# Layer 1 of a two-layer convolution kernel regrouped to four images per TensorE pass, and two small products of layer 2 placed elsewhere

**Profile.** One profiled execution on the slowest core, in us unless ns is written; L12 is line 12 of the kernel. 1 busy time (PEld: TensorE's weight loads), 2 busy tenths in 40 slices (PEclk: granted clock), 3 DMA queues, 4 the chain that ended last, 5 costly groups with the idle time before them and its releaser, 6 DMA issues.

```text
span 4268.4 us, 129656 instructions
## 1 busy us (share of the span) xinstructions
PE 4089.7 (96%) x49344; PEld 3153.3 (74%) x49344; DVE 2998.0 (70%) x5336; ACT 2170.3 (51%) x3270; POOL 1407.0 (33%) x1125
## 2 busy tenths in 40 slices
PE   5999999999999997999999999999999999999995
PEld 4999999999999997766666666666666666666662
DVE  7778888888888887566666666666666666666666
ACT  2555555555555553344644644654654554564554
POOL 3111111111111111444443543444443443444441
PEclk7999999999999998999999999999999999999998
DMA  1344444444444443835435535534634534544632
GB/s 42 84 121 124 125 125 125 125 124 125 125 125 125 125 125 98 192 84 129 116 89 134 126 84 122 137 87 109 144 84 115 134 91 108 137 99 98 142 83 69
DMA packets 366300, 486.27 MB, mean 114 GB/s; under 512 B 30048, under 2 KB 292448, under 8 KB 341600
## 3 DMA queue, kind: packets, MB, share of 16 engines
q1 hardware_dynamic: 362928, 484.73, 45.9%
q10 hardware_dynamic: 3248, 0.24, 0.1%
HBM read 350.65 MB, written 134.22 MB: 114 GB/s over the span
## 4 chain that ended last, share of the span: by engine, by line
PE 87%; DVE 6%; ACT 3%; issue 3%; POOL 1%; ACTq 0%; DMA 0%; DVEq 0%; SPq 0%; POOLq 0%
PE bank L853 22%; PE bank L682 19%; PE bank L837 13%; PE bank L674 11%; PE bank L667 8%; PE bank L872 5%; PE bank L890 5%; PE bank L881 4%; DVE gate L1419 1%; PE bank L842 1%; ACT t_gate L1036 1%; DVE split L1379 1%; ACT t_out L1041 1%; DVE t_out L1131 1%; ACT t_gate L1013 1%
## 5 line engine op out<-in xcount | busy, mean ns | idle before, releaser
L853 PE MATMUL bank<-split,w_hi 128*128 128x512 f32 x4608 | 1209.1, 407 | 0.0
L628 POOL TENSOR_TENSOR split<-rawc,split 64x640 fp32r<-64x640 f32 (+1 forms) x512 | 785.4, 1534 | 819.6 <-DVE split L1379 781.1
L853 PEld LDWEIGHTS bank<-split,w_hi 128*128 128x128 f32 x4608 | 833.9, 190 | 189.5 <-issue 19.5
L968 ACT ACTIVATE res<-bank 128x512 f32<-128x512 f32 x1024 | 556.2, 595 | 802.5 <-PE bank L674 802.5
L1390 DVE SCALAR_TENSOR_TENSOR gate<-bank,col_o,t_gate 64x512 f32<-64x512 f32 x512 | 380.7, 744 | 823.7 <-ACT t_gate L1013 765.9
L682 PE MATMUL bank<-t_out,res 128*64 128x68 f32 x24576 | 844.1, 225 | 2.5 <-DVE res L1205 2.5
L674 PE MATMUL bank<-t_out,res 64*128 64x134 f32 x8192 | 835.4, 281 | 3.2 <-DVE res L1187 3.2
L1013 ACT ACTIVATE t_gate<-bank,col_o 64x512 f32<-64x512 f32 x512 | 350.2, 684 | 949.3 <-PE bank L853 944.6
L682 PEld LDWEIGHTS bank<-t_out,res 128*64 128x64 f32 x24576 | 771.3, 137 | 68.3 <-DVE res L1205 2.8
L1187 DVE TENSOR_TENSOR res<-res,bank 128x512 f32<-128x512 f32 x1024 | 658.2, 684 | 197.9 <-ACT res L968 184.1
L674 PEld LDWEIGHTS bank<-t_out,res 64*128 64x128 f32 x8192 | 734.0, 187 | 3.7 <-DVE res L1187 3.6
(11 more groups left out here) (140 smaller groups left out, 3233.9 us busy)
## 6 DMA issues: line engine op xcount, KB each, us to landing
rawc<-l_out SPq DMA_DIRECT2D x192, 576.0 KB, 7.5
res<-in_x SPq DMA_DIRECT2D x256, 256.0 KB, 3.0
l_out<-res SPq DMA_DIRECT2D x256, 256.0 KB, 2.3
stage<-l_out SPq DMA_DIRECT2D x512, 128.0 KB, 2.9
res<-l_out SPq DMA_DIRECT2D x128, 512.0 KB, 6.8
out_y<-t_out SPq DMA_DIRECT2D x256, 256.0 KB, 3.1
rawc<-l_out SPq DMA_DIRECT2D x64, 544.0 KB, 7.2
stage<-in_L_conv_pw_w ACTq DMA_DIRECT2D x4, 32.0 KB, 3.2
```

What stands on the lines that cost most here:

```text
L628: pool.tensor_tensor(low, rawc[lanes, slot, half * HALF_ROWS + lo:half * HALF_ROWS + hi, :], low, ALU.subtract).then_inc(split_done, 1)
L853: mm = nc.tensor.matmul(acc[:, :], w_hi[:, t, :], window(slice(0, P), i % 2, t), start=False, stop=(t == 8), skip_group_check=True)
L968: nc.scalar.activation(z[:, par, c, :, :].rearrange("p m u -> p (m u)"), bank[(1, 5)[par] + c][:, :], ACT.Copy, scale=SLOPE).then_inc(z_sc ...
```

**Starting point.**

- median of 3 runs: 4269.52 us (4269.36 to 4279.39)
- profiled execution: 4270.2 us, span 4268.4 us
- TensorE busy: 4089.7 us (96%)
- VectorE busy: 2998.0 us (70%)
- ScalarE busy: 2170.3 us (51%)
- GpSimd busy: 1407.0 us (33%)
- chain that ended last: PE 87%, DVE 6%, ACT 3%, issue 3%
- L667, `up_rows`: 4096 matmuls of 134 columns, busy 689.2 us, mean 288 ns
- L674, `up_cols`: 8192 matmuls of 134 columns, busy 835.4 us, mean 281 ns
- L682, `down`: 24576 matmuls of 68 columns, busy 844.1 us, mean 225 ns
- L968, ScalarE, the scaled copy: 1024, 128x512, mean 595 ns
- L977, ScalarE, copy of the rows-up result: 512, mean 600 ns
- L1187, VectorE, the max: 1024, mean 684 ns
- L1205, VectorE, copy of the first down result: 512, mean 691 ns

**Task.**

```python
# layer 1
y = (x + bias).reshape(b * c, 1, h, w)
y = jnp.repeat(jnp.repeat(y, 2, axis=2), 2, axis=3)
y = _conv_same(y, up_filter)                 # 12x12
y = jnp.where(y >= 0, y, 0.2 * y) * sqrt(2)
y = _conv_same(y, dn_filter)                 # 12x12
y = y.reshape(n, 1, 128, 2, 128, 2).mean(axis=(3, 5))
...
# layer 2
y = ln2d(x, ln1_w, ln1_b)                    # mean and variance over the image
y = pw(y, pw1_w, pw1_b)
y = dwconv3(y, dw_w, dw_b)
y = simple_gate(y)
s = y.mean(axis=(2, 3), keepdims=True)
w = jax.nn.sigmoid(pw(s, sca_w, sca_b))
y = pw(y * w, pw2_w, pw2_b)
x = x + beta1 * y
y2 = ln2d(x, ln2_w, ln2_b)
y2 = simple_gate(pw(y2, pw3_w, pw3_b))
return x + beta2 * pw(y2, pw4_w, pw4_b)
```

**Patch.** A phase of layer 1 now handles four images (256 phases instead of 512 steps). Each phase first issues all of its row-tile matmuls (both up products) and then all of its column-tile matmuls (both down products); the half that adds to a bank is issued two banks after the half that starts it. The rows-up result has two banks, the columns-up result four (before: two sets of two), and the copy of the first down result moves from VectorE to ScalarE; the copy of the final result becomes one 512-column instruction for four images instead of two of 256 columns. To free bank 7, prepared matrices are copied to memory first. In layer 2 the product for the channel attention is issued inside the first convolution block of a batch instead of behind it, and the product for the bias of the second normalization behind a block instead of ahead of it; VectorE's small preparations follow the latter.

```diff
@@ -28,7 +28,6 @@
     B, C, H, W = x.shape
     assert (C, H, W) == (64, P, P) and tuple(up_filter.shape) == (TAPS, TAPS)
     IMGS = B * C
-    STEPS = IMGS // 2
...
@@ -119,10 +119,11 @@
         res_home = res[:, :]
         raw = work(res_home, "p (s m w) -> p s m w", s=2, m=4, w=W)
         biased = work(res_home, "p (s m w) -> p s m w", s=2, m=4, w=W)
-        z = work(res_home, "p (s c m u) -> p s c m u", s=2, c=2, m=2, u=UP)
         y = work(res_home, "p (s m w) -> p s m w", s=2, m=4, w=W)
-        s1 = work(res_home, "p (s m u) -> p s m u", s=2, m=2, u=UP)
-        s3 = work(res_home, "p (s k m h) -> p s k m h", s=2, k=2, m=2, h=H)
+        s1 = work(res_home, "p (s m u) -> p s m u", s=2, m=4, u=UP)
+        spare_home = gate[:, STATS_END:HALF]
+        z = work(spare_home, "p (s i c m u) -> p s i c m u", s=2, i=2, c=2, m=2, u=UP)
+        s3 = work(spare_home, "p (s i k m h) -> p s i k m h", s=2, i=2, k=2, m=2, h=H)
 
 
...
@@ -278,7 +279,9 @@
 
         def tap_staged(t):
 
-            return t_gate2[:, t // 4, t % 4 * P:t % 4 * P + P] if t < 8 else tap_bank(t)
+            return t_gate2[:, t // 4, t % 4 * P:t % 4 * P + P] if t < 8 else gate2[:, 0, 0:P]
+
+        mats = gate2[:, 0, :]
 
         LATE = 2 * UNITS_PER
 
@@ -286,25 +289,26 @@
 
             return stage[:, v // 2, v % 2 * N:(v % 2 + 1) * N]
 
-        def each_step(eng, step, lags, beside=None):
-
+        LAGS = 5
+        START = 2 * STAGES
+
+        def each_phase(eng, phase, beside=None):
 
             def live(g):
-                return [0 <= g - lag < STEPS for lag in range(lags)]
-            for g in range(8):
-                step(g, g // 2, g % 4, live(g))
-            plain = LATE // 2 if beside else STEPS // 4
-            with eng.Fori(2, plain) as i:
-                for k in range(4):
-                    step(i * 4 + k, i * 2 + k // 2, k, [True] * lags)
+                return [0 <= g - lag < UNITS for lag in range(LAGS)]
+            for g in range(START):
+                phase(g, g % 2, live(g))
+            plain = LATE if beside else UNITS
+            with eng.Fori(START // 2, plain // 2) as i:
+                for k in range(2):
+                    phase(i * 2 + k, k, [True] * LAGS)
             if beside:
                 with eng.Fori(LATE // STAGES, UNITS // STAGES) as i:
-                    for k in range(2 * STAGES):
-                        step(i * 8 + k, i * 4 + k // 2, k % 4, [True] * lags)
-                        if k % 2 == 1:
-                            beside(i - LATE // STAGES, k // 2)
-            for g in range(STEPS, STEPS + lags - 1):
-                step(g, g // 2, g % 4, live(g))
+                    for k in range(STAGES):
+                        phase(i * STAGES + k, k % 2, [True] * LAGS)
+                        beside(i - LATE // STAGES, k)
+            for g in range(UNITS, UNITS + LAGS - 1):
+                phase(g, g % 2, live(g))
 
         UNITS = IMGS // 4
 
@@ -351,6 +355,8 @@
         SPLIT_AT = SLOTS - BLOCKS
         PIECES = ((0, 0, 5), (0, 5, PART_ROWS), (1, 0, 5), (1, 5, PART_ROWS))
         PIECE_AT = ((0,), (1,), (2, 3), ())
+        X_BANKS = (bank[0], bank[7])
+        Z_BANKS = (bank[1], bank[2], bank[5], bank[6])
         CONV_BANKS = (bank[0], bank[1], bank[2], bank[7])
         spare = bank[5]
 
...
@@ -379,7 +385,7 @@
                 sp.dma_start(raw[:, slot, :, :], x_rows[:, bass.ds(u * 4, 4), :]).then_inc(x_landed[slot], 16)
 
             def store(u, slot):
-                sp.wait_ge(y_ready, u * 2 + 2)
+                sp.wait_ge(y_ready, u + 1)
                 sp.dma_start(l0_rows[:, bass.ds(u * 4, 4), :], y[:, slot, :, :]).then_inc(y_stored[slot], 16)
 
             def load_chunk(b, c, slot, wait=True):
@@ -405,12 +411,12 @@
 
             def separable():
 
-                AHEAD = 4
+                AHEAD = 6
                 for u in range(AHEAD + 2):
                     load(u, u % 2, u >= 2)
                     if u >= AHEAD:
                         store(u - AHEAD, u % 2)
-                with sp.Fori(3, LATE // 2) as i:
+                with sp.Fori(AHEAD // 2 + 1, LATE // 2) as i:
...
@@ -656,23 +662,18 @@
 
         @block.tensor
         def _(pe):
-            def z_bank(par, c):
-
-                return bank[(1, 5)[par] + c]
-
-            def up_rows(half, kk, m):
-
-                slot, pos = kk // 2, 2 * (kk % 2) + m
+            def up_rows(half, slot, i, m):
+
                 rows, at = slice(TILE * half, TILE * half + TILE), UP_AT[half]
-                return nc.tensor.matmul(bank[0][:, m * UP + at:m * UP + at + UP_N], biased[rows, slot, pos, :],
+                return nc.tensor.matmul(X_BANKS[i][:, m * UP + at:m * UP + at + UP_N], biased[rows, slot, 2 * i + m, :],
                                         band[rows, 0, at:at + UP_N], start=(m == 0 and half == 0),
                                         stop=(half == 1), skip_group_check=True)
 
-            def up_cols(half, par, c, m):
+            def up_cols(half, par, i, c, m):
 
                 rows, at = slice(TILE * half, TILE * half + TILE), UP_AT[half]
-                return nc.tensor.matmul(z_bank(par, c)[:, m * UP + at:m * UP + at + UP_N],
-                                        s1[rows, par, m, c * P:(c + 1) * P], band[rows, 1, at:at + UP_N],
+                return nc.tensor.matmul(Z_BANKS[2 * i + c][:, m * UP + at:m * UP + at + UP_N],
+                                        s1[rows, par, 2 * i + m, c * P:(c + 1) * P], band[rows, 1, at:at + UP_N],
                                         start=(m == 0 and half == 0), stop=(half == 1), skip_group_check=True)
 
             def down(acc, data, a, k, start, stop):
@@ -684,67 +685,81 @@
                                           start=start, stop=stop, skip_group_check=True)
                 return mm
 
-            def step(g, u, k, live):
-                top, bottom = (k - 1) % 2, k % 2
-                if live[0]:
-                    if k % 2 == 0:
+            def phase(g, k, live):
+
+                def x_top(i):
+                    u = g
+                    if i == 0:
                         pe.wait_ge(x_biased, u + 1)
-                    if not (isinstance(g, int) and g < 1):
-                        pe.wait_ge(s1_out, g)
-                    up_rows(0, k, 0)
-                if live[2]:
-
-                    pe.wait_ge(s2_top, g - 1)
-                    up_cols(1, bottom, 0, 0)
-                if live[0]:
-                    up_rows(0, k, 1).then_inc(s1_top, 1)
-                if live[2]:
-                    up_cols(1, bottom, 0, 1).then_inc(s2_done, 1)
-                if live[1]:
-
-                    pe.wait_ge(s1_out, g)
-                    if not (isinstance(g, int) and g < 3):
-                        pe.wait_ge(z_ready, g * 2 - 4)
-                    up_cols(0, top, 0, 0)
-                if live[2]:
-                    up_cols(1, bottom, 1, 0)
-                if live[1]:
-                    up_cols(0, top, 0, 1)
-                if live[2]:
-                    up_cols(1, bottom, 1, 1).then_inc(s2_done, 1)
-                if live[1]:
-                    up_cols(0, top, 1, 0)
-                if live[0]:
-
-                    pe.wait_ge(s1_top, g + 1)
-                    up_rows(1, k, 0)
-                if live[1]:
-                    up_cols(0, top, 1, 1).then_inc(s2_top, 1)
-                if live[0]:
-                    up_rows(1, k, 1).then_inc(s1_done, 1)
-                if live[4]:
-
-                    h, par = g - 4, k % 2
-                    pe.wait_ge(s3_out, h + 1)
-                    if not (isinstance(h, int) and h < 1):
-                        pe.wait_ge(y_ready, h)
-                    for m in range(2):
-                        for r in range(2):
-                            mm = down(bank[4][:, m * W:(m + 1) * W], s3[:, par, r, m, :], 1, r,
-                                      m == 0 and r == 0, r == 1)
-                    mm.then_inc(s4_done, 1)
-                if live[3]:
-
-                    h, par = g - 3, (k - 3) % 2
-                    pe.wait_ge(z_ready, h * 2 + 2)
-                    if not (isinstance(h, int) and h < 1):
-                        pe.wait_ge(s3_out, h)
+                    if not (isinstance(u, int) and u < 1):
+                        pe.wait_ge(s1_out, u * 2 - 1 + i)
+                    yield up_rows(0, k, i, 0)
+                    yield up_rows(0, k, i, 1).then_inc(s1_top, 1)
+
+                def x_bottom(i):
+                    u = g - 1
+                    pe.wait_ge(s1_top, u * 2 + 1 + i)
+                    yield up_rows(1, 1 - k, i, 0)
+                    yield up_rows(1, 1 - k, i, 1).then_inc(s1_done, 1)
+
+                def z_top(i, c):
+                    u = g - 2
+                    if c == 0:
+                        pe.wait_ge(s1_out, u * 2 + 1 + i)
+                    if not (isinstance(u, int) and u < 1):
+                        pe.wait_ge(z_ready, u * 4 - 3 + 2 * i + c)
```

(248 more changed lines are left out.)

**Estimate beforehand.** The prediction took TensorE, which never waits in layer 1, as the bound. From 4269.5 us it took 95 for fewer rounds, added 13 for bank 3 and 6 for filling and draining, took 20 in layer 2: 4173 us, range 4138 to 4212.

**After the run.** The kernel now needs 2.4% less time.

| | before | after |
|---|---|---|
| median | 4273.15 us (4269.36 to 4279.39, 4 runs) | 4171.72 us (4171.21 to 4172.34, 4 runs) |
| profiled execution's span | 4268.4 us | 4170.2 us |
| layer 1, from TensorE's first up product to the first convolution product | 49.77 to 1703.14: 1653.4 us | 49.78 to 1613.55: 1563.8 us |
| layer 2, from there to the end | 2565.3 us | 2556.7 us |
| TensorE / VectorE / ScalarE busy | 4089.7 / 2998.0 / 2170.3 us | 4007.3 / 2624.5 / 2442.8 us |

The ratio is 0.9762 (95% interval 0.975 to 0.9774): the change takes 101 us off the median. Of the 98.2 us between the two profiled executions, 89.6 lie in layer 1 and 8.6 in layer 2. Layer 1's last product starts 18.1 us ahead of the first convolution product in both kernels, at 1685.08 and 1595.49 us; the table counts that stretch to layer 1.

A forecast was written before the change was run, and what follows sets the result against it.

The forecast's parts named there:

- half as many changes between row tiles and column tiles: Layer 1, TensorE: each round costs roughly 0.37 us beyond the steady pace; 256 rounds fewer save 95 us.
- The wait for bank 3: Layer 1: second half of the first down product waits for ScalarE's copy, 0.05 us per phase, 13 us lost.
- Filling the pipeline: Layer 1: filling and draining with four images costs about 6 us more.
- the bias product: Layer 2: it no longer waits ahead of a block, which gives back most of 22 us, say 20.
- The attention product: Layer 2: issued earlier, but its sigmoid still stands behind ScalarE's gate copy of block 0; the 17.7 us wait stays.
- The strongest way to a slower kernel: Layer 1: first down copy a whole copy late every phase, TensorE waits 141 us more, about 4314 us; slower had chance 0.04.

**Why the prediction was right, and where two of its terms were not.**

**The main cause: half as many changes between row tiles and column tiles.** The prediction held that TensorE never waits in layer 1, that each round of row-tile and column-tile matmuls costs about 0.37 us at its borders beyond the steady pace, and that 256 rounds fewer save 95 us. The mechanism was right and the size near: read from the starts of the matmuls, the borders of a round cost 0.355 us in the kernel before and 0.367 us in the changed one, and 512 x 0.355 less 256 x 0.367 is 88 us. With the four images of a phase issued in one, two and three rounds, and all the rest of the change but the order of ScalarE's copies left in, the kernel took 4171.72, 4253.92 and 4341.5 us, and four images took 5.99, 6.31 and 6.66 us on average. Two rounds are the number of the kernel before, whose four images took 6.29 us. So the extra banks, the halves issued two banks apart and ScalarE's copy bring nothing to the steady pace by themselves; that one long round needs each of them follows from the order of the work and was not tried. Going over to another buffer and bank without a change of the tile shape, in the middle of the column tiles, costs nothing. The Trainium skill, "TensorEngine Tiling (Array Packing)", section "Key Properties", says that changing the tiling mode drains TensorE. The traces agree that it costs time on both sides: 0.21 us instead of 0.11 between the starts of the last row-tile pair and the first column-tile matmul (907.38 to 907.59), and 0.22 us for the first pair behind the column tiles (904.65 to 904.87).

**The wait for bank 3 had the forecast size.** The first down product has a single bank, so its second half waits for ScalarE's copy of the first; the prediction gave that 0.05 us per phase, 13 us. No list of waits has it, since matmuls overlap and TensorE counts as busy. It shows in the starts of the down matmuls, averaged over 216 phases: pairs follow each other at 0.059 us, but the pair that needs the bank again, behind 64 matmuls, starts 0.006 us late and takes 0.095 us. That is 0.042 us per phase, 11 us, and it is gone in the kernels with two and three rounds, where the two halves stand in different rounds. Net of it the forecast gave 0.32 us per phase, and 0.30 was measured: 77 us instead of 82.

**Filling the pipeline was taken with the wrong sign.** The prediction added 6 us since each step of filling is now twice as long. Layer 1 gained 89.6 us, 12 more than the 77 of the steady part, and most of that came at the start: in the first 100 us of the span TensorE issued 1020 matmuls instead of 800, and at 24 per us that is 9 us. Emptying the pipeline was shorter too: from the last up product to the last down product 11.4 us instead of 13.0. In the kernel before TensorE waited three times, 2.2 us together, for the copy of its one rows-up bank while the pipeline filled, and later 2.2 and 1.0 us for VectorE's max; after the first of these its granted clock averaged 0.68 from 80 to 85 us, the lower level for part of it. It also rose to the upper level later, at 64.7 instead of 58.3 us. The changed kernel has two rows-up banks and a copy less on VectorE, and neither happens. The number of rounds is not the reason: with two rounds per four images, as before, layer 1 took 1644.6 us against 1653.4 before, although its steady phases took 0.02 us longer. That VectorE's preparation of weights was also moved to earlier phases is not the reason either: with it two phases later, layer 1 took 1562.4 us against 1563.8. Which of the other two parts counts for more was not tried.

**Layer 2: the mechanism of the bias product was right, its worth was over-sized.** The prediction took the product's whole wait, 22 us, for nearly gained (20 us). Layer 2 gained 8.6. With the bias product alone put back ahead of its block the kernel took 4186.91 us, and of the gain in layer 2 nothing was left (2568.3 us, against 2565.3 before the change and 2556.7 after it). The wait at the product fell from 22.2 to 3.4 us, but 12.2 us came up at the first feed-forward product, which now waits 0.86 us per batch for the bias sum: the change also moved that sum on VectorE, behind two casts and a gate, where it runs 2.9 us after its input is ready. What was missed is that the product's consumer had a place in another engine's order. With the sum alone put one slot earlier, ahead of the casts, that wait went and the kernel took 4159.45 us, 12 us less. The Trainium skill, "PSUM — Partial Sum Buffer", section "Engine vs sequencer instructions", calls VectorE's queue strictly first in, first out; the trace agrees, as the sum of 0.15 us ran behind 1.55 us of casts and 0.74 us of gate.

**The attention product brought as little as forecast.** The prediction left its wait of 17.7 us as it was, since ScalarE's sigmoid still stands behind its gate copy of block 0. Counted from the first matmul of its block (medians of 16 batches), the product starts at 2.47 us instead of 4.61, but the sigmoid ends at 7.50 instead of 7.15 and the first product with the scaled weights starts at 8.42 instead of 8.40. So nothing was gained, though the wait that is listed went from 17.7 to 15.0 us.

**The sum.** Forecast 4173 us, measured 4171.72 us. The two wrong terms (fill and drain 6 us lost instead of about 12 gained, layer 2 20 us gained instead of 8.6) and the 5 us of the steady part cancelled each other nearly, and that is luck: it is why the time was met within 2 us. The forecast also started from 4269.5 us, where the kernel before measured 4273.15 us over four runs, so that 96.5 us were forecast and 101 came. The strongest way to a slower kernel, the first down copy late by a whole copy in each phase, did not come: ScalarE had 58 us of idle time in 200, and in each of the 217 phases between 200 and 1500 us it stood idle for 0.23 to 0.34 us ahead of that copy, until TensorE had finished.

**What to carry to other kernels.**

Where row-tile and column-tile matmuls take turns, count the changes between them: one round of both cost about 0.36 us here even with nothing to wait for, so enough banks to issue twice the work per round may be worth having. When a product is moved to hide its wait, follow its result to the consumer as well: the saving is the wait less the one that appears there, and the consumer's place in its own engine's order decides. A short wait inside a dense run of matmuls is in no list of waits; average the distances between their starts over many periods.

**What the runs showed of the hardware.**

A round of row tiles (64x128) and column tiles (128x64) costs 0.355 to 0.367 us at its borders, none of it listed as idle time: 0.104 us in the first row-tile pair, 0.10 to 0.11 us going down to column tiles, 0.051 us in the first column-tile pair and 0.10 to 0.11 us coming back.

At the start of layer 1 the granted clock rose at 64.7 us before the change and at 58.3 us after it. Up to then TensorE had been busy for 4.25, 4.13 and most of 4.35 us in stretches of 5 us before, and for 5.00 us and most of 4.98 us after. The matmuls agree: single up products last 0.43 us ahead of the rise and 0.27 us behind it.
